# Another order at both ends of a graph-network kernel: the second node tile on VectorE and W_q in two halves at the start, the third feature tile's blocks turned in another order at the end

**Trace summary.** How to read it: one execution, slowest core, us unless ns; L and a number is a source line. 1 busy time by engine, 2 the same in 40 slices (tenths; PEclk the granted TensorE clock), 3 DMA queues, 4 the chain that set the end, 5 groups by cost and what they waited for, 6 DMA issues and landing times.

```text
span 174.2 us, 3024 instructions
## 1 busy us (share of the span) xinstructions
PE 165.6 (95%) x1131; PEld 108.9 (63%) x1132; DVE 137.9 (79%) x315; ACT 89.9 (52%) x163; POOL 7.6 (4%) x22
## 2 busy tenths in 40 slices
PE   7899999999999999999999999999999999999960
PEld 2388877545545546557777798684464574767940
DVE  2868889989947786999656785975999998597981
ACT  3426999839694779979416164217600505004050
POOL 5037000000000000000000000000000000000000
PEclk9999999999999999999999999999999999999998
DMA  5997970000610000000000000000294014050046
GB/s 186 362 328 185 346 261 0 0 4 0 218 43 0 4 0 0 0 4 2 0 4 0 0 4 0 0 4 4 70 336 186 0 28 119 6 147 0 4 124 172
DMA packets 11884, 13.71 MB, mean 79 GB/s; under 512 B 1458, under 2 KB 6748, under 8 KB 11868
## 3 DMA queue, kind: packets, MB, share of 16 engines
q1 hardware_dynamic: 10476, 12.13, 21.3%
q10 hardware_dynamic: 1072, 1.10, 1.8%
q0 software_dynamic: 320, 0.26, 0.7%
HBM read 10.92 MB, written 2.56 MB: 77 GB/s over the span
## 4 chain that ended last, share of the span: by engine, by line
PE 88%; DVE 3%; ACT 3%; DMA 2%; issue 1%; DVEq 0%; ACTq 0%
PE bank L978 24%; PE bank L708 20%; PE bank L638 8%; PE bank L659 4%; PE bank L732 4%; PE bank L722 4%; PE bank L751 4%; PE bank L685 4%; PE bank L650 3%; PE bank L630 3%; PE bank L1005 2%; PE bank L696 2%; DMA xs<-in_x 2%; DVE gl L1222 1%; DVE st L1054 1%
## 5 line engine op out<-in xcount | busy, mean ns | idle before, releaser
L978 PE MATMUL bank<-r,gh 128*128 128x512 f16 (+8 forms) x140 | 39.3, 314 | 0.0
L978 PE MATMUL bank<-r,gl 128*128 128x512 f16 (+8 forms) x140 | 39.3, 313 | 0.0
L708 PE MATMUL bank<-wc,xs 128*128 128x512 f32 (+1 forms) x80 | 38.5, 608 | 0.2 <-DVE gl L1222 0.2
L1085 DVE TENSOR_TENSOR ohb<-iota,bcol 128x1280 f16<-128x1280 f16 x25 | 20.5, 818 | 3.7 <-PE bank L650 3.7
L708 PEld LDWEIGHTS bank<-wc,xs 128*128 128x128 f32 (+1 forms) x80 | 13.6, 187 | 11.6 <-issue 11.6
L392 ACT ACTIVATE r<-bank 128x500 f16<-128x500 f32 x25 | 18.3, 764 | 3.4 <-PE bank L650 3.4
L978 PEld LDWEIGHTS bank<-r,gh 128*128 128x128 f16 (+1 forms) x140 | 13.5, 97 | 8.5 <-issue 0.3
L978 PEld LDWEIGHTS bank<-r,gl 128*128 128x128 f16 (+1 forms) x140 | 13.6, 97 | 8.2
L608 ACT ACTIVATE bw<-mv,epst 128x1 f32<-128x1 f32 x4 | 1.2, 295 | 31.0 <-DVE mv L1385 31.0
L638 PE MATMUL bank<-hT,r 128*128 128x256 f32 x64 | 14.5, 381 | 0.0
L650 PEld LDWEIGHTS bank<-ohv,ohb 128*128 128x128 f16 x250 | 9.7, 98 | 6.7 <-issue 5.3
(11 more groups left out here) (177 smaller groups left out, 267.1 us busy)
## 6 DMA issues: line engine op xcount, KB each, us to landing
xs<-in_x SPq DMA_DIRECT2D x15, 256.0 KB, 4.6
out<-xs SPq DMA_DIRECT2D x7, 256.0 KB
r<-in_L_gnn_Wq SPq DMA_DIRECT2D x1, 1024.0 KB, 7.5
r<-in_L_gnn_Wk SPq DMA_DIRECT2D x1, 1024.0 KB, 5.7
wc<-in_L_gnn_W_conv SPq DMA_DIRECT2D x1, 1024.0 KB, 9.1
wvo<-in_L_gnn_Wv SPq DMA_DIRECT2D x1, 1024.0 KB, 11.2
wvo<-in_L_gnn_Wo SPq DMA_DIRECT2D x1, 1024.0 KB, 5.3
xs<-in_x ACTq DMA_DIRECT2D x3, 256.0 KB, 4.2
```

The costliest lines, as they stand in the source:

```text
L708: last = nc.tensor.matmul(acc[0:n, :], xnT[:, f, i * P:i * P + n], wc[:, f, :], start=(f == 0), stop=(f == FT - 1))
L978: last = nc.tensor.matmul(acc[:, 0:cn], gg[0:n, s, f * P:(f + 1) * P], A16[0:n, s, c0:c0 + cn], start=(s == 0 and gg is gh), stop=(s == NT ...
L1085: last = V.tensor_tensor(oh[:, s0:s0 + n, :].rearrange("p s (m t) -> p s m t", t=2), iota16[:, 0:size].rearrange("p (m t) -> p m t", t=2). ...
```

**Starting point.**

| what | value |
| --- | --- |
| time, median of 3 runs (range) | 176.18 us (175.99 to 176.76) |
| the profiled execution: time / span in the trace | 176.07 us / 174.2 us |
| TensorE (PE) busy | 165.6 us, 95% of the span |
| VectorE (DVE) busy | 137.9 us, 79% |
| ScalarE (ACT) busy | 89.9 us, 52% |
| mean granted TensorE clock, share of full speed | 0.996 |
| the chain that ended last, by engine | PE 88%, DVE 3%, ACT 3%, DMA 2% |
| largest idle times of TensorE | 1.3 us for ScalarE in the tail, 1.2 us at the start for a constant, 0.6 us for the normalised x |
| DMA share from 169 to 170 us / 171 to 172 us | 0.99 / 0.98 |

**Task.**

```python
h = relu(layernorm(x))
xn = batchnorm(h, norm1_g, norm1_b)
agg = segment_sum(xn[src], dst) / maximum(deg, 1)
conv = relu(agg @ W_conv + b_conv)
# attention with random features on the first 256 node slots, 8 heads of 64
q, k, v = h @ Wq, h @ Wk, h @ Wv
qf, kf = phi(q * DH**-0.25, proj), phi(k * DH**-0.25, proj)   # exp(u - diag - max) / 16 + 1e-6
attn = (qf @ (kf^T v)) / (qf @ sum(kf) + 1e-6) @ Wo
out = x + batchnorm(conv + attn[pos] + h, norm2_g, norm2_b)
```

**Change tried.** At the start: W_q is loaded in two halves by columns, with x tiles 2 and 4 between them; W_k is issued after x tile 7 has landed instead of tile 9. Tile 1 is normalised by VectorE without the ReLU, turned before tile 0, and its ReLU is done with the copy to `hT`. The edge thresholds and the search are split into a part of two of ten columns (before the transposes) and one of eight (after them); fillers behind the transposes go from three to one. Statistics of tiles 3 and 5 stand before those of 2 and 4. At the end: feature tile 2's middle block is turned amid chunk 1 of feature tile 3's aggregation (before its source tile 7 of ten) and added and stored then; its blocks 0 and 2 are turned with the residual. In feature tile 3 VectorE scales block 0 and ScalarE blocks 1 (two pieces) and 2. SyncE issues the store of the very last rows.

The diff, with lines left out where they are unchanged:

```diff
 SLOW_LINKS = 8
-ROUSE, ROUSE_MORE = 18, 3
+TURN_AT = 7
+SEARCHED = 2
+ROUSE, ROUSE_NEXT = 18, 1
 EP, EJ = 125, E // 125
...
         edst2 = r2[0:EP, 1280:1280 + EJ // GR].bitcast(F16).rearrange("p (j t) -> p j t", t=2)
-        first = sb("first", [P, 2], F32)
+        first = sb("first", [P, 4], F32)
         rows = sb("rows", [P, 2], I32)
...
-        order = [("hT", 0), ("hT", 1), ("first",), ("q", 0), ("q", 1), ("hT", 2), ("hT", 3), ("hT", 4), ("hT", 5),
+        order = [("first",), ("hT", 1), ("hT", 0), ("q", 0), ("q", 1), ("hT", 2), ("hT", 3), ("hT", 4), ("hT", 5),
                  ("consts",), ("k", 0), ("hT", 6), ("hT", 7), ("hT", 8), ("hT", 9), ("dq",), ("k", 1), ("uk", 0), ("uk", 1),
...
             order_end += [("agg", f, 0), ("agg", f, 1)] + [("zT", f - 1, j) for j in range(3)] + [("agg", f, 2)]
-        order_end += [("agg", FT - 1, c) for c in range(len(LAST_CHUNKS))] + [("zT", FT - 2, j) for j in (1, 2, 0)]
+        order_end += [("agg", FT - 1, c) for c in range(2)] + [("zT", FT - 2, 1)]
+        order_end += [("agg", FT - 1, c) for c in range(2, len(LAST_CHUNKS))]
+        order_end += [("zT", FT - 2, j) for j in (0, 2)]
         order_end += [("zT", FT - 1, j) for j in range(3)]
...
         pj_in = sem("pj_in")
-        wq_in = sem("wq_in")
+        wq_in = [sem(f"wq_in{i}") for i in range(2)]
         wk_in = sem("wk_in")
...
         h_ready = sem("h_ready")
+        n1_ready = sem("n1_ready")
         rows_ready = sem("rows_ready")
...
             sp.dma_start(edst[:, :], dst.rearrange("(p j) -> p j", p=EP)).then_inc(dst_in, 16)
-            sp.dma_start(wq, w_q.rearrange("(t p) n -> p t n", p=P)).then_inc(wq_in, 16)
-            for i in (2, 4, 6, 7, 8, 9):
+            wq_rows = w_q.rearrange("(t p) n -> p t n", p=P)
+            sp.dma_start(wq[:, :, 0:2 * P], wq_rows[:, :, 0:2 * P]).then_inc(wq_in[0], 16)
+            load_x(2)
+            load_x(4)
+            sp.dma_start(wq[:, :, 2 * P:D], wq_rows[:, :, 2 * P:D]).then_inc(wq_in[1], 16)
+            for i in (6, 7, 8, 9):
                 if i == NT - 1:
...
                 sp.dma_start(pj[:, :, k * DH:(k + 1) * DH], proj.rearrange("(t p) d -> p t d", p=P)).then_inc(pj_in, 16)
-            sp.wait_ge(x_in[NT - 1], 16)
+            sp.wait_ge(x_in[7], 16)
             sp.dma_start(wk, w_k.rearrange("(t p) n -> p t n", p=P)).then_inc(wk_in, 16)
...
                 c = slice(f * P, (f + 1) * P)
-                for j in {FT - 2: (2, 0, 1), FT - 1: (0, 2)}.get(f, (0, 1, 2)):
+                for j in {FT - 2: (1, 0, 2), FT - 1: (0, 2)}.get(f, (0, 1, 2)):
                     stored(sp, "zT", f, j)
...
                     else:
-                        for i in range(8, NT if f < FT - 1 else 9):
+                        for i in range(8, NT):
                             sp.dma_start(out[i * P:i * P + rows_of(i), c], xs[0:rows_of(i), i, c]).then_inc(o_out, 16)
...
-            def store_hT(i):
+            def store_hT(i, func=ACT.Copy):
                 n = rows_of(i)
...
                 act.activation(hT[:, :, i * P:i * P + n], acc[:, :].rearrange("p (t n) -> p t n", t=FT)[:, :, 0:n],
-                               ACT.Copy).then_inc(read("hT", i), 1)
+                               func).then_inc(read("hT", i), 1)
...
             ln_tile(0)
-            ln_tile(1)
+            store_hT(1, ACT.Relu)
             store_hT(0)
-            store_hT(1)
             ln_std_of(1)
...
             ln_tile(5)
+            qk_copy(0, 0)
             ln_std_of(2)
-            qk_copy(0, 0)
             store_hT(2)
...
                     copy_turned(f - 1, 0)
+                    copy_turned(f - 1, 2)
                 act.wait_ge(st2_ready, f + 1)
-                for a, b in ((0, 512), (512, 1024), (1024, N)) if f < FT - 1 else ((0, 256), (256, 512), (1024, N)):
+                for a, b in ((0, 512), (512, 1024), (1024, N)) if f < FT - 1 else ((512, 768), (768, 1024), (1024, N)):
                     act.activation(yT[:, f, a:b], yT[:, f, a:b], ACT.Identity,
...
             act.dma_start(out[512:1024, c].rearrange("(t p) n -> p t n", p=P), xs[:, 4:8, c]).then_inc(o_out, 16)
-            stored(act, "zT", FT - 1, 2)
-            act.dma_start(out[(NT - 1) * P:N, c], xs[0:LAST, NT - 1, c]).then_inc(o_out, 16)
...
             def transpose_h(i):
-                pe.wait_ge(h_ready, i + 1)
+                if i == 1:
+                    pe.wait_ge(n1_ready, 1)
+                else:
+                    pe.wait_ge(h_ready, max(i, 1))
                 acc = pe_open(pe, "hT", i)
...
-            def edge_search():
-                pe.wait_ge(nb_ready, 1)
-                acc = pe_open(pe, "first")
+            def edge_search(part):
+                pe.wait_ge(nb_ready, part + 1)
+                if part == 0:
+                    pe_open(pe, "first")
+                acc = bank[uses[("first",)][0]]
+                a, b = ((0, SEARCHED), (SEARCHED, EJ // GR))[part]
                 for hf in range(2):
-                    for j in range(EJ // GR):
-                        last = nc.tensor.matmul(acc[0:GROWS, hf:hf + 1], below[:, j, hf * GROWS:(hf + 1) * GROWS],
-                                                cone[0:EP, 0:1], start=(j == 0), stop=(j == EJ // GR - 1))
-                last.then_inc(full("first"), 1)
+                    for j in range(a, b):
+                        last = nc.tensor.matmul(acc[0:GROWS, 2 * part + hf:2 * part + hf + 1],
+                                                below[:, j, hf * GROWS:(hf + 1) * GROWS], cone[0:EP, 0:1],
+                                                start=(j == a), stop=(j == b - 1))
+                if part:
+                    last.then_inc(full("first"), 1)
...
             rouse(ROUSE)
+            edge_search(0)
             pe.wait_ge(id_set, 1)
+            transpose_h(1)
             transpose_h(0)
-            transpose_h(1)
-            edge_search()
-            rouse(ROUSE_MORE)
+            rouse(ROUSE_NEXT)
+            edge_search(1)
             stored(pe, "hT", 0)
             stored(pe, "hT", 1)
-            pe.wait_ge(wq_in, 16)
+            pe.wait_ge(wq_in[0], 16)
             qk("q", wq, 0)
+            pe.wait_ge(wq_in[1], 16)
             qk("q", wq, 1)
...
                 for s in range(NT):
+                    if (f, c, s) == (FT - 1, 1, TURN_AT):
+                        transpose_z(FT - 2, (1,))
                     n = rows_of(s)
...
                 pe.wait_ge(z_act, 3 * f + j + 1)
-                for i in range(4 * j, 4 * j + 4):
+                for i in range(4 * j, min(4 * j + 4, NT)):
+                    n = rows_of(i)
                     pe.wait_ge(x_in[i], 32)
...
                     nc.tensor.matmul(acc[:, o:o + P], yT[:, f, i * P:(i + 1) * P], ident[:, :], start=True, stop=False)
-                    last = nc.tensor.matmul(acc[:, o:o + P], ident[:, :], xs[:, i, f * P:(f + 1) * P], start=False, stop=True)
+                    last = nc.tensor.matmul(acc[:, o:o + P], ident[0:n, :], xs[0:n, i, f * P:(f + 1) * P], start=False, stop=True)
                 last.then_inc(full("zT", f, j), 1)
...
                         pe.wait_ge(z_act, 3 * f + j + 1)
-                    elif j == 1:
+                    elif j == 0:
                         pe.wait_ge(z_dve, 1)
...
                     for i in range(4 * j, min(4 * j + 4, NT)):
-                        if f == FT - 1 and i in (0, 2):
-                            pe.wait_ge(z_act, 3 * f + i // 2 + 1)
+                        if f == FT - 1 and i in (4, 6):
+                            pe.wait_ge(z_act, 3 * f + i // 2 - 1)
                         o = (i - 4 * j) * P
...
                 aggregate(FT - 1, c)
-            transpose_z(FT - 2, (1, 2))
             turn_with_residual(FT - 2, 0)
+            turn_with_residual(FT - 2, 2)
             transpose_z(FT - 1)
...
-            def ln_stats(gi):
-                a, b = LN_GROUPS[gi]
-                for i in range(a, b):
-                    if i == NT - 1:
-                        dve.wait_ge(pad_zero, 1)
-                    dve.wait_ge(x_in[i], 16)
-                    ins = V.bn_stats(st[:, i, :], xs[:, i, :])
-                link(ins)
-                for i in range(a, b):
+            def ln_stats(i):
+                if i == NT - 1:
+                    dve.wait_ge(pad_zero, 1)
+                dve.wait_ge(x_in[i], 16)
+                return V.bn_stats(st[:, i, :], xs[:, i, :])
+
+            def ln_moments(gi):
+                for i in range(*LN_GROUPS[gi]):
                     ins = V.bn_aggr(mv[:, i, :], st[:, i, :])
...
+            def normal_second():
+                dve.wait_ge(ln_ready, 1)
+                V.tensor_scalar(xs[:, 1, :], xs[:, 1, :], lnw[:, 2, 1:2], lnw[:, 3, 1:2], ALU.mult, ALU.add).then_inc(n1_ready, 1)
+
             def first_rows():
                 acc = landed(dve, "first")
-                V.tensor_scalar(first[0:GROWS, :], acc[0:GROWS, 0:2], -1.0, 0.0, ALU.add, ALU.max).then_inc(read("first"), 1)
```

(43 more changed lines are left out.)

**Forecast.** The prediction took TensorE, busy 95% of the span, to bound the kernel. From 176.2 us it took 0.6 for the start, 0.1 for the last sums and 0.5 for the stores: 175.0 us, 8 in 10 between 174.0 and 176.2.

**Effect.** The edit hardly moved the run time (-0.35%).

| what | before | after |
| --- | --- | --- |
| median of 20 executions each | 176.24 us | 175.69 us |
| ratio, 95% interval | | 0.9965 (0.995 to 0.9979) |
| the profiled execution: time / span | 176.07 / 174.2 us | 175.08 / 173.3 us |
| first row of the query product | 10.83 us | 9.59 us |
| first row of the key product | 19.96 us | 18.80 us |

The change gains 0.35% (0.55 us between the medians), about half of the 1.2 us that were forecast. The profiled execution after is among the shortest of its kind: it lies 0.6 us under its median, the one before 0.2 us under its own. So the traces tell in which stage time came or went, and the timed medians how much the kernel has of it.

A forecast was written before the change was run, and what follows sets the result against it.

The forecast's parts named there:

- the 0.5% that had been given 0.31: Whole kernel: time within 0.5% of the kernel before, chance 0.31; faster by over 0.5% had 0.61, slower 0.08.
- The start had been put at -0.6 us: Start: query product 0.7 us earlier, 0.1 us of it lost on VectorE, whose edge work barely moves, leaving -0.6 us.
- The tail had been put at -0.6: Tail: last sums end earlier, say -0.1 us, and the stores and their shorter last issue give -0.5 us.
- What shortens TensorE's line is carried nearly whole to the end: Whole kernel: time taken off TensorE's line before the first query product reaches the end nearly whole, TensorE being 95% busy.
- The query product near 10.1 us, 0.7 earlier: Start: parallel normalisation, the split search and two fillers fewer start the query product near 10.1 instead of 10.83 us.
- the end of the transposes at 8.9 us: Start: both first transposes end near 8.9 instead of 9.21 us, as VectorE normalises tile 1 while ScalarE does tile 0.
- W_q's first half "should be there": Start: W_q's first half should have landed when the query product starts near 10.1 us.
- the feared case: W_q's halves or x come later in smaller packets, TensorE stands before the query product, ScalarE's last additions collide: 176.8 us.
- -0.1 for the sums: Tail: longer TensorE and ScalarE tails against VectorE's scaling of block 0; last sums end within 0.2 us of before, say -0.1.
- -0.5 for the stores: End: 256 KB of stores gone earlier, and the last store's 1.68 us issue on ScalarE becomes short on SyncE: -0.5 us.
- Turning the middle block early: Tail: puts four transposes, about 0.45 us, ahead of the final aggregation's end; in return they leave the line behind it.

**Why the prediction was wrong.**

**The main cause of what was measured.** The gain of 0.35% comes from the start alone. With the start's edits alone the kernel took 175.49 us against the 175.92 of the kernel before (ratio 0.9967), with the tail's alone 176.30 (1.0022). In the start three things move together: TensorE reaches the query product at 9.6 to 9.9 instead of 10.8 us, ScalarE's normalisations of tiles 2 to 5 start at 13.3 to 13.6 instead of 14.9 us, and W_k is issued behind x tile 7 instead of tile 9. The first and the third were tested. With tile 1 given back to ScalarE, the query product came at 10.1 us and the ratio was 0.9983. With only W_k's issue put back the kernel took 176.21 against 176.06 us, no gain left in the median: five of its eleven executions took some 177 us, and the trace of one of them waits 1.6 us for W_k. The earlier statistics and normalisations of tiles 2 to 5 had no run of their own.

**Forecast: 175.0 us, 1.2 under the kernel before. Measured: 175.69, 0.55 under.** The side was right, and 175.69 lies in the stated range of 174.0 to 176.2, but the gain was about half of the forecast, within the 0.5% that had been given 0.31. The start had been put at -0.6 us, and the start alone gave -0.43 between the medians (-0.58 by the ratio). The tail had been put at -0.6 and gave nothing. So the missing half is the tail's.

**"What shortens TensorE's line is carried nearly whole to the end": wrong as a rule.** TensorE was busy 95% of the span, and from that I argued that only its own line counts. With one filler product instead of three in the kernel before, the query product started 0.43 us earlier, the key product 0.20, the last feature tile 0.17, and the time stayed (176.16 against 176.18). The busy engine had its next gate close behind it: the normalisations by statistics, scales and ScalarE, and the copy of q that frees the bank. In the trace of the change, which moves those as well, 1.09 of 1.24 us were carried. The prediction noted this move as a side effect (statistics about 1 us earlier, measured 1.6 at ScalarE's normalisations) and not as the condition of the gain.

**The query product near 10.1 us, 0.7 earlier: mechanism right, size low.** It came at 9.59 and, in a second trace of the same kernel, 9.86. I had put the end of the transposes at 8.9 us; it was 8.63 and, in the second trace, 8.92. The second part of the thresholds ended at 8.54 instead of 8.8. From the first normalisation to the query product the change saves 1.13 us in both traces: giving tile 1 back to ScalarE costs 0.47 of it, and two fillers fewer in the kernel before save 0.43. In the first trace x tile 0 also landed 0.16 us earlier (3.88 against 4.04 us), no work of the change; 0.11 us of it reached the first normalisation. From the query product to the last feature tile only 0.15 us of the 1.24 was lost.

**W_q's first half "should be there": it was, and so was the whole of it.** With W_q in one piece the query product came at 9.60 us and the kernel took 175.35 against 176.06 us, no slower than with the halves. With the halves the rate from 4 to 6 us was 234 to 322 GB/s over seven traces, with one piece 306 to 335 over four. W_k went out at 11.9 us in the trace with one piece, and at 12.6 to 14.4 with halves; in the two traces of the whole change it landed about 0.1 us or less ahead of the key product. So the feared case, that smaller packets make the loads behind them late, was partly there, but it was the key product that waited and not the query product. The Trainium skill, "Perfetto Trace Analysis", section "DMA Optimizations", lets splitting help where the DMA engines are generally idle, and warns of pieces under 2 KB. Here the engines were not idle (share 0.77 to 1.07 from 4 to 12 us) and splitting brought nothing, and the rows went from 2 KB to 1 KB with a mostly lower rate. So the traces agree with the warning; they don't test the case of idle engines.

**Unseen: W_k's slack.** The kernel before had about 0.7 us between W_k's landing and its use, and the change used it up. In two more profiled executions with the new start (the start alone, and the whole change with the last store issued by ScalarE) W_k was waited for, 1.9 and 1.2 us, when x tile 7 landed at 14.1 and 14.4 us. Loading W_k in halves, though, left the median at 175.50 us beside 175.61 of the whole change. So this explains the two long executions that were profiled; for the middle one nothing shows it.

**The tail, -0.1 for the sums: 0.2 off; -0.5 for the stores: the step that failed most.** Turning the middle block early lengthened the aggregation's stretch, as said (forecast 0.45 us; first product to last, 11.4 against 10.9 us). The later savings nearly paid for it: 17.16 against 17.06 us to the last addition. But the stretch behind the last addition was 3.86 us instead of 3.77. I had read a DMA share of 0.99 and an issue of 1.68 us as the end's limit. What stands behind the last addition are the transfers of the last feature tile's own 640,000 bytes, at 292 and 299 GB/s in their fullest microsecond, and then about 1.4 us with hardly any traffic. In all eleven traces this stretch took 3.8 to 4.0 us: 3.77, 3.92 and 3.97 with the old order of stores, 3.81 to 3.87 with the new one, and 4.01 with the new one and the last rows' store issued by ScalarE. So an early store of other bytes didn't shorten it, and the step of the prediction that these stores and the short issue give 0.5 us failed whole. With the last rows' store given back to ScalarE the kernel took 175.65 us, like the whole change. Without the 0.5 us the sum would have been 175.5.

**What stays open.** The tail alone cost 0.4 us in time (interval 0.05 to 0.7) while its trace shows 0.1. And the traces of the whole change lie 0.7 to 0.9 us of span under the one before, the medians 0.3 to 0.55 us apart; loads that land at varying times (`dst`, x tile 7, W_k) now meet engines that wait for them, but which of them holds up the middle execution wasn't isolated. A fourth candidate is TensorE itself. The eighteen filler products that open its list, which the change leaves alone, ended anywhere from 6.7 to 8.2 us over the eleven traces, while VectorE's normalised tile is there at 7.3 to 7.7. In one trace the fillers ended last, and the query product came 0.7 us later behind the first normalisation than in the others with the same start.

**What to carry to other kernels.**

Where one engine is busy nearly all the time, look for the next gate (what would have to be waited for next) behind the work that you shorten before you book the gain: here the transposes of the next tiles, a bank still to be emptied, and a weight load. When compute moves earlier, list the landing time of every load against its new first use and move the issues along; a split that nothing waits for brought nothing here and may slow the loads behind it. At the end, ask which bytes become ready last: here an earlier store of other bytes emptied the queues and didn't move the end.

**What the runs showed of the hardware.**

The landing of an early load varied more between executions than the differences under study: x tile 7, issued within the first 7 us, landed at 12.6 to 14.4 us over six traces with the same order of loads and at 11.9 in the one with W_q in one piece (W_k's issue, which waits for it, shows it). W_k itself took 5.5 to 6.5 us. An issue of one store of 98 rows took 1.4 to 1.7 us on ScalarE's queue in three traces and 0.8 us in a fourth, and the time of the kernel didn't follow it.

TensorE's opening fillers, eighteen equal products back to back, came 0.43 us apart at first and 0.21 us apart later. The later pace began at 4.2 us in the trace with W_q in one piece and at about 7 us in the one with W_k behind tile 9, while the granted clock in the windows reads 1.00 of full speed all the while. What sets the moment, no run here shows.
